# Down products of a mixture-of-experts kernel: narrow third block on both column halves of the array, block-by-block order, one branch around an empty loop

**Profile.** How to read it: one execution, slowest core, us unless ns; L and a number is a source line. 1 busy time by engine, 2 the same in 40 slices (tenths; PEclk the granted TensorE clock), 3 DMA queues, 4 the chain that set the end, 5 groups by cost and what they waited for, 6 DMA issues and landing times.

```text
span 1157.2 us, 16845 instructions
## 1 busy us (share of the span) xinstructions
PE 930.2 (80%) x6135; PEld 613.5 (53%) x6135; DVE 667.9 (58%) x1278; ACT 509.6 (44%) x649; POOL 196.6 (17%) x199
## 2 busy tenths in 40 slices
PE   6854899999999999999999999999993032815653
PEld 4321587776655655665675777788881021701211
DVE  5342746825645555555645666556650587776973
ACT  3411241125534533534543545554530599334651
POOL 2000001173010110110011010011111000347554
PEclk8986989999999999999999999999997555655665
DMA  9992000656666466466566767677651355014118
GB/s 338 317 369 97 0 2 1 211 206 234 206 191 207 129 188 204 129 186 211 160 181 186 236 221 217 209 244 220 213 181 18 128 191 203 1 50 168 37 63 192
DMA packets 136786, 195.18 MB, mean 169 GB/s; under 512 B 10017, under 2 KB 85921, under 8 KB 136450
## 3 DMA queue, kind: packets, MB, share of 16 engines
q1 hardware_dynamic: 124544, 163.48, 42.4%
q0 software_dynamic: 11184, 30.33, 10.7%
q10 hardware_dynamic: 978, 0.30, 0.1%
HBM read 145.88 MB, written 48.20 MB: 168 GB/s over the span
## 4 chain that ended last, share of the span: by engine, by line
PE 51%; DVE 17%; issue 8%; DMA 7%; POOL 6%; ACT 6%; another core or an unknown queue 3%; DVEq 1%; SPq 1%; POOLq 0%; ACTq 0%
PE ps L1835 25%; PE ps L1845 18%; DMA xbs<-xs_rows 3%; POOL xs_rows L599 3%; DVE wbuf L1253 2%; ACT wbuf L796 2%; DMA area<-n_L_ffn_shared_up_w_dram 2%; PE ps L1757 2%; PE ps L1825 1%; POOL xg_rows L661 1%; PE ps L1731 1%; DMA area<-og_rows,back 1%; DVE hbuf L1233 1%; POOL area L685 1%
## 5 line engine op out<-in xcount | busy, mean ns | idle before, releaser
L1835 PE MATMUL ps<-area,wbuf 128*128 128x256 f16 (+6 forms) x3840 | 448.1, 278 | 1.8 <-ACT area L786 1.8
L1835 PEld LDWEIGHTS ps<-area,wbuf 128*128 128x128 f16 x3840 | 374.4, 98 | 67.7 <-issue 3.4
L1253 DVE SCALAR_TENSOR_TENSOR wbuf<-area,wbuf 128x2048 f16<-128x2048 f32 x96 | 217.2, 2290 | 109.6 <-ACT wbuf L796 109.6
L1845 PE MATMUL ps<-wbuf,area 128*128 128x512 f16 (+6 forms) x1152 | 265.0, 380 | 0.0
L1845 PEld LDWEIGHTS ps<-wbuf,area 128*128 128x128 f16 (+6 forms) x1152 | 105.0, 100 | 151.0 <-issue 49.1
L796 ACT ACTIVATE wbuf<-area 128x2048 f16<-128x2048 f32 x96 | 179.9, 1905 | 0.0
L608 POOL DMA_INDIRECT acc_rows<-xbs,slot x40 | 60.8, 1521 | 553.6 <-DVE xbs L1280 429.3
L767 ACT ACTIVATE sil<-ps 128x512 f32<-128x512 f32 (+6 forms) x112 | 53.7, 480 | 168.5 <-PE ps L1835 168.5
L1233 DVE SCALAR_TENSOR_TENSOR hbuf<-ps,sil 128x512 f32<-128x512 f32 (+6 forms) x112 | 61.6, 550 | 88.2 <-PE ps L1835 88.1
L774 ACT CAST area<-hbuf 128x512 f16<-128x512 f32 (+2 forms) x48 | 29.1, 607 | 124.4 <-DVE hbuf L1233 124.4
L777 ACT CAST area<-hbuf 128x304 f16<-128x304 f32 (+3 forms) x64 | 27.8, 435 | 98.8 <-DVE hbuf L1233 98.8
(11 more groups left out here) (341 smaller groups left out, 923.8 us busy)
## 6 DMA issues: line engine op xcount, KB each, us to landing
area<-_L_ffn_gate_up_proj_dram SPq DMA_DIRECT2D x128, 512.0 KB, 4.5
area<-in_L_ffn_down_proj_dram SPq DMA_DIRECT2D x32, 1024.0 KB, 6.8
xs_rows<-area SPq DMA_DIRECT2D x1, 17457.0 KB, 52.4
area<-in_L_ffn_Wg_dram SPq DMA_DIRECT2D x8, 1024.0 KB, 5.7
xbs<-xs_rows SPq DMA_DIRECT2D x28, 264.5 KB, 7.9
area<-in_L_ffn_Wd_dram SPq DMA_DIRECT2D x8, 512.0 KB, 6.5
acc_rows<-rtb POOLq DMA_DIRECT2D x1, 2304.0 KB, 15.5
wbuf<-in_x_dram SPq DMA_DIRECT2D x4, 512.0 KB, 6.2
```

What stands on the lines that cost most here:

```text
L1253: dve.scalar_tensor_tensor(out=wbuf[:, at, 1, c * CH:(c + 1) * CH], in0=stage[:, n % NSTG, :], scalar=WSCALE, in1=wbuf[:, at, 0, c * CH:(c ...
L1835: last = pe.matmul(to[:, j * n:(j + 1) * n], wbuf[:, par, wh, n0:n0 + P], xT(at, n)[:, xh * CC + k, :], start=first, stop=(k == CC - 1 and ...
L1845: last = pe.matmul(to[0:m, :], hT(n)[:, kk, hh, b0:b0 + m], wbuf[:, par, wh, n0:n0 + C], start=(kk == 0 and hh == 0 and wh == 0), stop=(kk ...
```

**Old kernel.**

| what | before |
|---|---|
| time, median of 3 runs | 1158.22 us (1157.74 to 1159.21) |
| profiled execution, its own time | 1159.06 us |
| profiled execution, span of the trace | 1157.2 us |
| TensorE matmul (PE), busy | 930.2 us, 80% of the span |
| VectorE (DVE), ScalarE (ACT), GpSimd (POOL), busy | 667.9, 509.6, 196.6 us |
| stretch 395 to 440 us, a window of three blocks: PE, DVE, ACT busy | 45.00, 23.15, 20.98 of 45.00 us |
| granted TensorE clock in that stretch | 1.00 |
| chain that ended last, largest lines | gate/up matmuls L1835 25%, down matmuls L1845 18% |

**Task.**

```python
logits = x @ router_weight                       # 1024 tokens, 16 experts
top_vals, top_idx = jax.lax.top_k(softmax(logits), 4)
aff = zeros.at[arange(T)[:, None], top_idx].set(top_vals)
gate, up = split(einsum('th,ehi->eti', x, gate_up_proj), 2)   # h 512, i 1024
h = silu(gate) * up
expert_out = einsum('eti,eih->eth', h, down_proj)
routed = einsum('te,eth->th', aff, expert_out)
shared = (silu(x @ shared_gate_w) * (x @ shared_up_w)) @ shared_down_w
out = routed + shared
```

**Patch.** The down products of a window are made block by block instead of slice by slice. A last block of at most 64 rows in a routed window is made by a new function: two slices kk at a time, the even one into PSUM partitions from 0, the odd one into partitions from 64 of the same bank, so that each half of the bank gathers half of the sum. ScalarE copies the upper half to a tile, VectorE adds the lower half and scales the sum. The overflow loop is put inside one branch on all five engines (shown for TensorE's outer lines). In the last shared window the transposes of the first routed rows move into the second block.

```diff
+            def down_pair(to, par, k2, b0, m, n):
+                for hh, wh in ((0, 0), (0, 1), (1, 0)):
+                    for j in range(2):
+                        kk = k2 + j
+                        n0 = 4 * CH + kk * C
+                        last = pe.matmul(to[j * (P // 2):j * (P // 2) + m, :], hT(n)[:, kk, hh, b0:b0 + m],
+                                         wbuf[:, par, wh, n0:n0 + C], start=(k2 == 0 and hh == 0 and wh == 0),
+                                         stop=(k2 == KD - 2 and hh == 1))
+                return last
...
-                for kk in range(KD):
-                    if kk % 4 == 0:
-                        converted(w, 4 + kk // 4)
-                    pe.wait_ge(s_hlo, unit0[w] + (kk // 2 + 1 if per == 1 else kk + 1))
-                    for b, (b0, m) in enumerate(blocks[w]):
-                        last = down_k(bank[4 + b], par, kk, b0, m, n)
-                        if kk == KD - 1:
-                            last.then_inc(s_down, 1)
-                    if w + 1 == NSW and kk in (3, 5, 7) and (kk - 3) // 2 < len(blocks[NSW]):
-                        rows_T(NSW, (kk - 3) // 2)
+                for b, (b0, m) in enumerate(blocks[w]):
+                    if w >= NSW and m <= P // 2:
+                        for k2 in range(0, KD, 2):
+                            last = down_pair(bank[4 + b], par, k2, b0, m, n)
+                        last.then_inc(s_down, 1)
+                        continue
+                    for kk in range(KD):
+                        if b == 0 and kk % 4 == 0:
+                            converted(w, 4 + kk // 4)
+                        if b == 0:
+                            pe.wait_ge(s_hlo, unit0[w] + (kk // 2 + 1 if per == 1 else kk + 1))
...
+                        if w + 1 == NSW and b == 1 and kk in (1, 3, 5) and kk // 2 < len(blocks[NSW]):
+                            rows_T(NSW, kk // 2)
+                    last.then_inc(s_down, 1)
...
+                if w >= NSW and blocks[w][-1][1] <= P // 2:
+                    b, m = len(blocks[w]) - 1, blocks[w][-1][1]
+                    act.wait_ge(s_down, block0[w + 1])
+                    if halves_before(w):
+                        act.wait_ge(s_osb, block0[w] - block0[NSW])
+                    act.copy(rtb[0:m, :], bank[4 + b][P // 2:P // 2 + m, :]).then_inc(s_half, 1)
...
+                if m <= P // 2:
+                    dve.wait_ge(s_half, halves_before(w) + 1)
+                    link(dve.tensor_tensor(rtb[0:m, :], rtb[0:m, :], bank[4 + b][0:m, :], ALU.add))
+                    dve.tensor_scalar(osb[0:m, b, :], rtb[0:m, :], pw[0:m, w % 3, b:b + 1], 1.0 / WSCALE,
+                                      ALU.mult, ALU.mult).then_inc(s_osb, 1)
+                    return
...
-            with pe.Fori(0, MAXOV) as t:
-                with pe.If(t < nov):
...
+            with pe.If(nov > 0):
+                with pe.Fori(0, MAXOV) as t:
+                    with pe.If(t < nov):
...
```

More of the change, by code:

```diff
@@ L303, in metaformer_kernel @@
         s_slot = sem("s_slot")
+        s_half = sem("s_half")
         s_over = sem("s_over")
@@ L406, in slots_used, with halves_before @@
             return sum(len(blocks[v]) > b for v in range(NSW, w + 1))
+        def halves_before(w):
+            return sum(blocks[v][-1][1] <= P // 2 for v in range(NSW, w))
         def slot_before(w, b):
@@ L503, in _ @@
             nov = sp.value_load(ntile[0:1, 0:1], min_val=0, max_val=MAXOV)
[L504 to L512, removed]
+            with sp.If(nov > 0):
+                with sp.Fori(0, MAXOV) as t:
+                    with sp.If(t < nov):
+                        rk = sp.value_load(tab[0:1, bass.ds(t, 1)], min_val=0, max_val=E0 - 1)
+                        e = sp.value_load(ordi[0:1, bass.ds(rk, 1)], min_val=0, max_val=E0 - 1)
+                        sp.wait_ge(s_vend, t + 1)
+                        sp.dma_start(xs[:, 0, :].bitcast(I32), xs_dram[bass.ds(t * P + OVB, P), :]).then_inc(s_xsl[0], 16)
+                        for c in range(NPC):
+                            load_chunk(vst[:, c, :], s_vw, e, c)
+                    sp.end_ifs()
+            sp.end_ifs()
             for m in range(E1 + 1):
@@ L613, in _ @@
             nov = pool.value_load(ntile[0:1, 0:1], min_val=0, max_val=MAXOV)
[L614 to L623, removed]
+            with pool.If(nov > 0):
+                with pool.Fori(0, MAXOV) as t:
+                    with pool.If(t < nov):
+                        pool.wait_ge(s_slot, t + (ROUTED + 1))
+                        pool.wait_ge(s_osb, t + (ROUTED + 1))
+                        pool.sem_inc(s_adding, 1)
+                        pool.indirect_dma_start(acc_dram, bass.IndirectOffsetOnAxis(slot[:, 0, 0:1], 0), osb[:, 0, :], None,
+                                                compute_op=ALU.add).then_inc(s_ost, 16)
+                        pool.wait_ge(s_ost, t * 16 + (16 * ROUTED + 16))
+                        pool.sem_inc(s_vend, 1)
+                    pool.end_ifs()
+            pool.end_ifs()
             link(pool.memset(mhalf[:, :], -0.5))
@@ L840, in _ @@
             nov = act.value_load(ntile[0:1, 0:1], min_val=0, max_val=MAXOV)
[L841 to L859, removed]
@@ new lines, in _ @@
+            with act.If(nov > 0):
+                with act.Fori(0, MAXOV) as t:
+                    with act.If(t < nov):
+                        act.wait_ge(s_vend, t + 1)
+                        act.wait_ge(s_vw, t * 160 + 160)
+                        for c in range(NPC):
+                            act.activation(wbuf[:, 1, 0, c * CH:(c + 1) * CH], vst[:, c, :], ACT.Copy, scale=WSCALE)\
+                                .then_inc(s_hi, 1)
+                        act.wait_ge(s_xtr, t + (BLOCKS + 1))
+                        act.copy(xT(0, P), bank[7][:, :].bitcast(F16).rearrange("p (k n) -> p k n", n=P)).then_inc(s_xTs, 1)
+                        for q in range(4):
+                            act.wait_ge(s_gu, t * 8 + (2 * UNITS + 2 * q + 1))
+                            if q >= 2:
+                                act.wait_ge(s_h, t * 4 + (UNITS + q - 1))
+                            act.activation(sil[:, q % 2, 0:2 * P], bank[2 * (q % 2)][:, 0:2 * P], ACT.Silu,
+                                           scale=1.0 / WSCALE).then_inc(s_sil, 1)
+                            act.wait_ge(s_h, t * 4 + (UNITS + q + 1))
+                            act.copy(hT(P)[:, 2 * q:2 * q + 2, 0, :],
+                                     hbuf[:, q % 2, 0:2 * P].rearrange("p (k n) -> p k n", k=2)).then_inc(s_hhi, 1)
+                    act.end_ifs()
@@ L1338, in _ @@
             nov = dve.value_load(ntile[0:1, 0:1], min_val=0, max_val=MAXOV)
[L1339 to L1364, removed]
@@ new lines, in _ @@
+            with dve.If(nov > 0):
+                with dve.Fori(0, MAXOV) as t:
+                    with dve.If(t < nov):
+                        rk = dve.value_load(tab[0:1, bass.ds(t, 1)], min_val=0, max_val=E0 - 1)
+                        dve.wait_ge(s_xsl[0], t * 16 + (LOADS0 + 16))
+                        dve.tensor_scalar(pw[:, 0, 0:1], ext(0)[:, bass.ds(rk, 1)], 1.0, None, ALU.mult)
+                        dve.tensor_scalar(slot[:, 0, 0:1], ext(0)[:, E0:E0 + 1], 1.0, None, ALU.mult).then_inc(s_slot, 1)
+                        for c in range(NPC):
+                            dve.wait_ge(s_hi, t * NPC + (PIECES + c + 1))
+                            dve.scalar_tensor_tensor(out=wbuf[:, 1, 1, c * CH:(c + 1) * CH], in0=vst[:, c, :],
+                                                     scalar=WSCALE, in1=wbuf[:, 1, 0, c * CH:(c + 1) * CH],
+                                                     op0=ALU.mult, op1=ALU.subtract).then_inc(s_lo, 1)
+                        for q in range(4):
+                            dve.wait_ge(s_gu, t * 8 + (2 * UNITS + 2 * q + 2))
+                            dve.wait_ge(s_sil, t * 4 + (UNITS + q + 1))
+                            dve.scalar_tensor_tensor(out=hbuf[:, q % 2, 0:2 * P], in0=bank[2 * (q % 2) + 1][:, 0:2 * P],
+                                                     scalar=1.0 / WSCALE, in1=sil[:, q % 2, 0:2 * P],
+                                                     op0=ALU.mult, op1=ALU.mult).then_inc(s_h, 1)
+                            dve.wait_ge(s_hhi, t * 4 + (UNITS + q + 1))
+                            at = hT(P)[:, 2 * q:2 * q + 2]
+                            dve.tensor_tensor(at[:, :, 1, :], hbuf[:, q % 2, 0:2 * P].rearrange("p (k n) -> p k n", k=2),
+                                              at[:, :, 0, :], ALU.subtract).then_inc(s_hlo, 1)
+                        dve.wait_ge(s_down, t + (BLOCKS + 1))
+                        dve.wait_ge(s_slot, t + (ROUTED + 1))
+                        dve.tensor_scalar(osb[:, 0, :], bank[4][:, :], pw[:, 0, 0:1], 1.0 / WSCALE, ALU.mult, ALU.mult)\
+                            .then_inc(s_osb, 1)
+                    dve.end_ifs()
@@ L1909, in _ @@
```

(27 more changed lines are left out.)

**After the run.** The edit saved 4.1% of the run time.

The changed kernel took 1110.08 us (median of four runs, 1109.56 to 1110.83) against 1157.98 us for the kernel before beside it: a ratio of 0.9589, 95% interval 0.9572 to 0.9607, or 47.9 us less. The span of the profiled execution fell from 1157.2 to 1107.9 us, by 49.3.

What follows compares the result with a forecast made beforehand. TensorE was taken as the limit in the routed stage. From 1158.2 us, 21 us for the third block's pairs and 16 us at the stage's end were subtracted, giving 1121; predicted 1120 us, range 1112 to 1138.

Steps and rivals of the forecast that it cites:

- the block order: Routed windows' down products: running them block by block asks for the last hidden values sooner, expected to cost under 1 us.
- The third block's products: Down products of eight windows: 24 matmuls as 12 pairs save 23.0 us at full overlap; 21 us taken.
- both of the slower ends: Pair halves in down products: draining each other, 0.38 us a matmul, 1169; or running in turn, 1142, one chance in six.
- The added copy and addition off the path: ScalarE copy and VectorE addition fall in the following 12 us of gate/up products, beside idle time, and cost nothing.
- The wait for the last hidden values: Down products: block by block order asks for these values sooner, expected to cost under 1 us.
- The end of the stage: Behind the last window: scatter-adds replace the empty loop, reload starts 16.7 us earlier, less about 1 us for the branch; 16 us.

**Why the prediction was wrong: the fast side was missed by the price of changing tile shape.**

The prediction forecast faster, 1120 us with a range of 1112 to 1138; the kernel took 1110.08. That the pairs overlap and that the branch takes the empty loop off the path was right. The step that failed is the block order: it was held for a cost of up to 1 us and saved some 12 us, because each change between a full and a narrow stationary tile had cost about 0.107 us, which the average of 0.24 us a matmul hid.

The cause of the 47.9 us that the kernel won (49.3 in the profiled executions) is thus threefold: in the eight wide windows (two blocks of 128 token rows and a third of at most 64) 20.7 us from the pairs and 12.0 from the fewer changes of shape, of which the stretch of the windows shows 32.65 us together, and 16.7 us at the end of the stage, where the reload of the accumulated rows no longer waits for the empty loop.

**The third block's products, forecast to save 21 us (23 at full overlap), saved 32.7.** The prediction took a window's average, 17.27 us over 72 down matmuls or 0.24 us, as the price of each. But that was an average over two things. The chain of waits of the kernel before already told them apart, in a three-block window and in the two-block one after it (600 to 660 us: start us, us, engine and line; L1845 is the down product):

```profile
606.44 17.05 PE ps L1845 x72
...
645.46 10.36 PE ps L1845 x48
```

Where there is no narrow block, 48 matmuls take 10.36 us, 0.216 each. At that price 72 take 15.55 us, and in a window with a third block of 48 rows 1.72 us of the 17.27 are something else. The timeline of weight loads of the kernel before, 398 to 404.8 us, shows what (start us, us, engine, line, shape, and in brackets the loader's idle time ahead of the first):

```profile
399.10 0.98 PEld L1845 LDWEIGHTS ps<-wbuf,area 128*128 128x128 f16 x6
400.50 0.34 PEld L1845 LDWEIGHTS ps<-wbuf,area 128*48 128x48 f16 x3 [0.42 <-issue]
401.26 0.98 PEld L1845 LDWEIGHTS ps<-wbuf,area 128*128 128x128 f16 x6 [0.42 <-issue]
402.66 0.34 PEld L1845 LDWEIGHTS ps<-wbuf,area 128*48 128x48 f16 x3 [0.42 <-issue]
```

Within a shape a weight load (0.10 us) hides under the matmul before it, as the 0.216 us a matmul show. At each change between the 128-column and the 48-column tile the loader stands still for 0.42 us, and the products lose about a tenth of a microsecond: from 399.10 to 401.26 us nine matmuls and two changes take 2.16 us, 9 x 0.216 and 2 x 0.108. The old order went through all blocks for each of eight slices, so it changed between wide and narrow 16 times a window. Fifteen of these changes lie in the 17.27 us, the last in the gate/up run behind (12.51 us there, 12.40 behind full tiles); another in the 17.27 leads from the transposes ahead, whose tile has 48 rows, to the first full tile. That makes 1.72 / 16 = 0.107 us each. With 16 to 64 columns in the narrow tile the same sum gives 0.10 to 0.11. So the windows won by two effects, of which the prediction counted one:

- Pairs: 12 matmul slots of 0.216 us saved a window, 2.59 us, 20.7 us over eight windows. This is the term the prediction had; both halves do run together, since 24 narrow matmuls take 2.71 us in the kernel after, 12 x 0.216 us and one change of shape. In turn they would have taken 24 x 0.216 = 5.2 us, and more if they had drained each other, so both of the slower ends that the prediction named are out. (The change back to full tiles lies in the gate/up run of 12.51 us; the full blocks' 10.47 us are 48 x 0.216 and the change from the transposes, and were 10.36 in the last three-block window, which has none ahead.) That the forecast 21 us came so near is partly luck: 0.24 us for a slot was too much, which gave 23, and the 2 us taken off for less than full overlap were not needed.
- Order: block by block there are 2 changes of shape instead of 16, 14 x 0.107 = 1.50 us a window, 12.0 us over eight. The prediction held the order for a cost of up to 1 us. With the block order alone the same stretch became 11.3 us shorter.

Together that is 32.7 us, and the stretch from the first three-block products to the last scaling became 32.65 us shorter. Each part was also run by itself, in a window with a third block of 48 rows. With the block order alone its 72 down matmuls took 15.76 us; with the pairs alone in the old order, which halves the changes to 8, the 60 slots took 13.83 us; with the narrow block computed at full width (from the window's last 128 rows, which leaves its output wrong), so that no shape changes among the products, the 72 took 15.65 us, and that kernel took 0.9886 of the time before (0.9864 to 0.9909) although its matmuls were as many and their tiles larger. Had a narrow matmul been dear by itself, the order alone would have left the 17.27 us as they were.

The Trainium skill's page "TensorEngine Tiling (Array Packing)", under "Key Properties", says that changing the tiling mode drains TensorE, while changing to another tile of the same mode does not. The traces fit that, with about 0.107 us for a change between tiles of 128 and of at most 64 columns, and none between 128 and 112 columns, since the two-block windows of 240 rows, in the old order, took 10.36 us for their 48 as well. By that rule the two halves of a pair are tiles of one mode, and 2.71 us for the 24 leave no room for a change between them. That the 0.107 us is such a drain is not shown: the runs show only that it comes with the change of shape and that the weight load behind the change starts late.

**The added copy and addition off the path: right.** They ran at the start of the next window's gate/up products, which began at 404.75 us in this window of the kernel after (timeline, 399 to 406 us):

```profile
404.86 0.58 ACT L832 COPY rtb<-ps 48x512 f32<-48x512 f32 x1 [5.30 <-PE ps L1880]
405.57 0.68 DVE L1299 TENSOR_TENSOR rtb<-rtb,ps 48x512 f32<-48x512 f32 x1 [1.56 <-ACT rtb L832]
```

The gate/up runs of 12.51 us that follow the down products kept their length.

**The wait for the last hidden values, forecast at under 1 us: it stayed small, though the order was no cost.** Block by block, the first block's products ask for them sooner. In a window of 304 rows of the kernel after TensorE passed from one down product to the next without a wait; the chain there is TensorE alone. Over the whole kernel the page of the profile puts 0.6 us of the idle time ahead of the full blocks' weight loads down to them.

**The end of the stage, forecast to save 16 us, saved 16.7, by other steps than forecast, so that the near hit is partly luck.** The reload was forecast 16.7 us earlier behind the last scaling (16.9 by the forecast's own marks, 901.41 less 884.5) and came 14.3 us earlier (8.47 us instead of 22.74). Most of the missing 2.6 us lies in the second scatter-add: it was taken to land 5.74 us after its start, as the first did before, and took 7.4 us (847.82 to the reload at 855.23). The next stage's weight loads, set free by the same branch, were issued at 847.20 and moved beside it: 239 GB/s in these 7.4 us, against 50 GB/s in the 5.74 before. It also started 1.06 us behind the last scaling instead of 0.1: block 0's scaling was 5.18 us ahead of block 1's and not 5.8, and block 1's no longer queued behind it, so the last scaling ended sooner. On the other hand the way from reload to normalization got 2.4 us shorter (23.28 to 20.86), which was not in the sum: the weight loads used to be issued at 900.36, just ahead of the reload at 901.41, and the first sum had to wait for 6.6 us; now it starts 2.7 us behind the reload. The branch alone gave 9.0 and 2.5 us of this, and that kernel took 0.9899 of the time before (0.9878 to 0.9921). The other 5.3 us of the wait for the reload come from the block order, but only together with the branch: the order lets the first scatter-add start 5.5 us ahead of the second, before the weight loads, so that it took 5.5 us to the start of the second instead of 9.4. With the order alone the reload stayed 22.73 us behind the last scaling, hidden behind the loop.

**The range.** It was built for halves that might not overlap, on the slow side, and left 8 us on the fast side. Nothing in it stood for a second cost inside the 0.24 us, which the block order removes.

**What to carry to other kernels.**

Before an average duration is used as a price, hold it against the same instruction where its neighbours are alike: here 48 matmuls without narrow ones took 0.216 us each and the mixed 72 took 0.24. Narrow stationary tiles belong together, in one run, and two of them on the two column halves cost one; where they can't be grouped, padding them to a wider tile can be faster than leaving them narrow (15.65 us for the 72 here, against 17.27). A gain at the end of a stage is bounded by what waits behind the thing removed, and loads set free by the change should be counted as traffic beside that.

**What the runs showed of the hardware that was not expected.**

An earlier finish was followed by a longer wait and a lower clock. In the last shared window the transposes of the first routed rows moved forward, and ScalarE's first conversion behind them started 4.40 us after the first of them (275.61 to 280.01) instead of 7.10 (276.12 to 283.22). TensorE then ran out of work earlier and stood idle for 3.09 us instead of 1.36 while it waited for the next rows, whose load took 9.78 us instead of 7.60. The timeline of TensorE after, 274 to 307 us:

```profile
280.73 13.20 PE L1860 MATMUL ps<-area,wbuf 128*128 128x320 f16 x96
297.02 1.00 PE L1850 MATMUL ps<-ident,xbs 128*128 128x128 f16 x8 [3.09 <-DMA xbs<-xs_rows]
297.82 8.01 PE L1860 MATMUL ps<-area,wbuf 128*128 128x320 f16 x48
305.66 0.61 PE L1850 MATMUL ps<-ident,xbs 128*128 128x128 f16 x8
```

and the windows view (us, PE busy, PEld, DVE, ACT and POOL busy, granted clock, DMA share, GB/s):

```profile
288.00:297.00 9.00, 5.93 (x44) 4.04 (x42) 5.50 (x10) 4.64 (x8) 0.00 (x0) 1.00 1.03 341
297.00:302.00 5.00, 4.98 (x30) 3.41 (x31) 1.29 (x3) 3.26 (x3) 0.00 (x0) 0.66 0.44 170
```

After the longer wait the granted clock was 0.66 on average over the next 5 us, part of it at the lower of its two levels, 1.2 GHz; the eight transposes took 1.00 us instead of 0.62, and the 48 gate matmuls that followed were 1.28 us longer (7.80 us in the chain, against 6.52). Before, at 290 to 303 us, it stayed at 1.00; the same transposes and matmuls in the timeline of TensorE before, 276 to 307 us:

```profile
297.95 0.62 PE L1825 MATMUL ps<-ident,xbs 128*128 128x128 f16 x8 [1.36 <-DMA xbs<-xs_rows]
298.41 6.68 PE L1835 MATMUL ps<-area,wbuf 128*128 128x320 f16 x48
```

In the kernel with the block order alone, which has the same earlier transposes, the wait was 3.16 us, the clock 0.66 and the same run took 7.75 us; in the three other kernels, which have the transposes where they were, the wait was 1.03 to 1.51 us and the clock stayed at 1.00. The longer load and the slower run together used up the lead: the first three-block products start no earlier after than before (313.10 and 312.36 us).

An empty loop's iteration costs 0.66 us of VectorE's sequencer in the kernel before, with the body skipped, 32 times over. In the kernel with the pairs alone, whose loop is the same, an iteration took 0.53 us. What sets that is open; it was not tried.
